# Row products of the convolutions from high and low parts in place of whole fp32 operands

**Profiler page.** One profiled execution on the slowest core, in us unless ns is written; L12 is line 12 of the kernel. 1 busy time (PEld: TensorE's weight loads), 2 busy tenths in 40 slices (PEclk: granted clock), 3 DMA queues, 4 the chain that ended last, 5 costly groups with the idle time before them and its releaser, 6 DMA issues. The chain is left out here.

```text
span 2479.0 us, 72034 instructions
## 1 busy us (share of the span) xinstructions
PE 2435.6 (98%) x20544; PEld 2307.5 (93%) x20544; DVE 2266.0 (91%) x8796; ACT 1673.7 (68%) x5713; POOL 821.4 (33%) x1515
## 2 busy tenths in 40 slices
PE   8999999989999999999999999999999999999998
PEld 7999999989999999999999999999999989999998
DVE  6999888889998888999999899999899989999998
ACT  6998888974444444555555588877787765565555
POOL 1121221111111111343343355555555543333333
PEclk9999999999999999999999999999999999999999
DMA  6333333334233233534434432223322224434432
GB/s 143 74 83 85 85 80 73 82 81 113 68 66 73 64 71 72 145 92 99 104 89 104 113 89 64 64 64 79 70 64 64 70 61 98 106 92 99 104 91 79
DMA packets 636300, 211.73 MB, mean 85 GB/s; under 512 B 513008, under 2 KB 636144, under 8 KB 636144
## 3 DMA queue, kind: packets, MB, share of 16 engines
q1 hardware_dynamic: 636144, 210.19, 35.4%
HBM read 147.20 MB, written 62.91 MB: 85 GB/s over the span
## 5 line engine op out<-in xcount | busy, mean ns | idle before, releaser
L772 ACT ACTIVATE prob<-score,neg_max 128x128 f32<-128x128 f32 x1536 | 595.8, 394 | 70.2 <-DVE neg_max L1058 69.9
L623 PE MATMUL bank<-w_hi,xT_hi 128*128 128x384 f32 x1728 | 598.6, 346 | 0.0
L623 PE MATMUL bank<-w_hi,xT_lo 128*128 128x384 f32 x1728 | 582.4, 337 | 0.0
L623 PE MATMUL bank<-w_lo,xT_hi 128*128 128x384 f32 x1728 | 582.0, 337 | 0.0
L623 PEld LDWEIGHTS bank<-w_lo,xT_hi 128*128 128x128 f32 x1728 | 325.7, 188 | 0.0
L623 PEld LDWEIGHTS bank<-w_hi,xT_hi 128*128 128x128 f32 x1728 | 325.4, 188 | 0.0
L623 PEld LDWEIGHTS bank<-w_hi,xT_lo 128*128 128x128 f32 x1728 | 324.7, 188 | 0.0
L772 ACT ACTIVATION_READ_ACCUMULATOR prob<-score,neg_max 128x1 f32 x1536 | 295.8, 193 | 0.0
L875 ACT ACTIVATE side_hi<-score 128x384 fp32r<-128x384 f32 x192 | 101.0, 526 | 210.7 <-DVE score L1337 210.7
L430 PE MATMUL bank<-xT_hi,w_hi 128*128 128x256 f32 x1152 | 212.6, 293 | 12.2 <-ACT w_hi L693 9.5
L492 PE MATMUL bank<-ident,prob 128*128 128x128 f32 x1536 | 204.6, 277 | 10.8 <-POOL prob L1475 5.4
(11 more groups left out here) (125 smaller groups left out, 6375.5 us busy)
## 6 DMA issues: line engine op xcount, KB each, us to landing
between<-y_out SPq DMA_DIRECT2D x256, 192.0 KB, 1.9
x_in<-between SPq DMA_DIRECT2D x512, 96.0 KB, 3.0
x_res<-between SPq DMA_DIRECT2D x96, 384.0 KB, 3.5
adj_in<-in_adj SPq DMA_DIRECT2D x160, 128.0 KB, 3.2
x_in<-in_x SPq DMA_DIRECT2D x128, 96.0 KB, 3.3
x_res<-in_x SPq DMA_DIRECT2D x32, 384.0 KB, 3.5
out_dram<-y_out SPq DMA_DIRECT2D x64, 192.0 KB, 1.9
w_raw<-in_L_gnn_Wk SPq DMA_DIRECT2D x2, 576.0 KB, 6.3
```

The source lines that it names most:

```text
L623: last = nc.tensor.matmul(dst, xT[a][:, c, g * N:(g + 1) * N], w[b][:, weight, c, :], start=x == 0, stop=x == len(steps) - 1)
L772: last = nc.scalar.activation(prob[g][:, r, m, :], score[g][:, r, m, :], ACT.Exp, bias=neg_max[g][:, hd:hd + 1], scale=-1.0, accum_out=p_s ...
```

**Starting point.**

- median of three runs: 2478.85 us (2478.54 to 2479.03)
- the profiled execution's own time: 2480.69 us
- its span in the trace: 2479.0 us
- granted TensorE clock, mean: 0.995 of full speed
- PE busy: 2435.6 us (98%)
- PEld (weight loads, beside PE) busy: 2307.5 us (93%)
- VectorE busy: 2266.0 us (91%)
- ScalarE busy: 1673.7 us (68%)
- GpSimd busy: 821.4 us (33%)
- row products, line 412, PE: 1152 records, 144.1 us
- projections, line 623, PE: 5184 records, 1763.0 us

**Reference program.**

```python
u = jnp.einsum('bid,bjd->bij', h, h) / temper      # products of the rows with themselves
a = jax.nn.softmax(u, axis=-1)
delta = a * adjacency_matrix
attn = delta / (jnp.sum(delta, axis=-1, keepdims=True) + 1e-10)
hl, hs, hr = h @ wl.T + b_l, h @ ws.T + b_s, h @ wr.T + b_r
ctx = (attn * upper) @ hl + diag(attn)[..., None] * hs + (attn * lower) @ hr
o = relu((ctx - mean) / jnp.sqrt(var + LN_EPS) * g + beta)
```

**Change tried.** The products are taken from `xT_hi` and `xT_lo` in place of `hT`. For each graph the three high-by-high matmuls run first, for both graphs, and then, after the wait for the low part, the six mixed ones of each graph. The wait of VectorE's transposition for the products is taken out. Each matmul has 128 columns.

```diff
-            def products_of_rows(ph, i, g):
-                n = 2 * (i + PAIRS * ph["k"]) + g
-                pe.wait_ge(rows_transposed, i + 1 + PAIRS * ph["p"])
-                hold(pe, dT_ready, n - 1)
-                for c in range(C):
-                    cols = hT[:, c, g * N:(g + 1) * N]
-                    last = nc.tensor.matmul(U_BANKS[g][:, 0:N], cols, cols, start=c == 0, stop=c == C - 1)
-                last.then_inc(u_in_psum, 1)
+            def products_of_rows(ph, i, s):
+
+                n = 2 * (i + PAIRS * ph["k"])
+                hi, lo = xT_hi[s], xT_lo[s]
+                for g in range(2):
+                    pe.wait_ge(xT_hi_ready, i + 1 + PAIRS * ph["p"])
+                    hold(pe, dT_ready, n + g - 1)
+                    cols = slice(g * N, (g + 1) * N)
+                    for c in range(C):
+                        nc.tensor.matmul(U_BANKS[g][:, 0:N], hi[:, c, cols], hi[:, c, cols], start=c == 0, stop=False)
+                for g in range(2):
+                    pe.wait_ge(xT_lo_ready, i + 1 + PAIRS * ph["p"])
+                    cols = slice(g * N, (g + 1) * N)
+                    for c in range(C):
+                        nc.tensor.matmul(U_BANKS[g][:, 0:N], hi[:, c, cols], lo[:, c, cols], start=False, stop=False)
+                        last = nc.tensor.matmul(U_BANKS[g][:, 0:N], lo[:, c, cols], hi[:, c, cols], start=False, stop=c == C - 1)
+                    last.then_inc(u_in_psum, 1)
...
-                        for g in range(2):
-                            products_of_rows(PHASES[ph["p"] + 1], 0, g)
+                        products_of_rows(PHASES[ph["p"] + 1], 0, 0)
...
-                        products_of_rows(ph, i, 0)
-                        products_of_rows(ph, i, 1)
+                        products_of_rows(ph, i, s)
...
-                user, at = previous_rows(ph, j, 1)
-                if user and user["kind"] == "gcn":
-                    dve.wait_ge(u_in_psum, 2 * (at + 1 + PAIRS * user["k"]))
```

**Forecast.** TensorE was taken to bound the kernel: 18 new matmuls at 105 ns (1.89 us) for 12 fp32 records (1.25 us) add 0.64 us per pair, 61 us over 96 pairs, giving 2540 us, range 2462 to 2730.

**Effect.** Change in run time: +2.4%.

The changed kernel takes 2537.93 us (median of four runs, 2536.78 to 2539.18) beside 2478.94 us for the kernel before in the same series (2478.54 to 2483.54). The ratio is 1.0237, with a 95% interval of 1.0225 to 1.0250: 2.4% slower. The profiled span grew from 2479.0 to 2535.6 us, by 56.6 us, at a granted clock of 0.996; the medians are 59.0 us apart.

The account below looks back on a forecast made before the run.

Parts of the forecast that it names:

- TensorE bounds the stage: In a 40 us stretch of the last convolution TensorE is busy 40.00 us, so row products cost in full, 96 pairs.
- The price, 105 ns: Likeliest cost of each of the 18 new 128-column row-product matmuls, read from the transposes of line 520: 1.89 us per pair.
- The sum, 0.64 us more per pair: Row products on TensorE: 18 new matmuls at 1.89 us replace 12 fp32 records at 1.25 us; 61 us over 96 pairs.
- The term of the products: The forecast's row-product cost per pair on TensorE: 1.89 us added, 1.25 us removed, 0.64 us more.
- The lower bound: New row-product matmuls at about 67 ns, near the old cost; at 60 ns, 0.17 us saved per pair, 2463 us.
- The chance of 0.27 for a faster kernel: The prediction's chance that the whole kernel gets faster, beside 0.08 within 0.2% and 0.65 slower.
- The upper bound: New row-product matmuls at four passes, 208 ns each: 3.74 us, 2.5 us more per pair, 2718 us.
- No wait for the low part of the rows: Before the row products VectorE finishes the low part at 2202.01, products start at 2202.06, high ones first: no wait expected.
- The earlier release of the transposition: The next rows' transposition is released earlier, off the path; little gain, as it waits rather for VectorE's own order.

**Why the prediction was right.**

**The main cause.** The change replaces 12 records of fp32 with 18 fp32r matmuls on a TensorE that is busy all the time, and each of them, old or new, takes 112 ns. Six more at 112 ns are 0.67 us per pair, and the stretch with the products grew from 2.16 to 2.83 us. With the six high-by-low matmuls left out it was 2.16 us again and the kernel took 2479.1 us, against 2477.9 us for the kernel before beside it. The price of each new matmul goes with the 128 columns of weights that it loads, and not with the 128 columns that it streams: with half the weight columns the spacing fell from 112 to 60 ns and the kernel took 2462.5 us; with half the streamed columns the spacing stayed at 112 ns and the kernel took 2542.0 us. (Half the weight columns also write half the output partitions; no run parts the two.) What sets the 112 ns of an old fp32 record was not tried.

**TensorE bounds the stage, and its cost is paid in full, once per pair.** Right, within a tenth. The step grew from 13.40 to 14.02 us on average over 94 convolution steps: 0.67 us added between the last context line and the second projection matmul, and 0.05 us given back in the rest of the step. Over 94 steps 0.62 us is 58 us, beside 59.0 us between the medians.

**The price, 105 ns, taken from the 128-column transposes with fresh weights.** Right in kind, that such a matmul costs as much as a full weight-loading record, and a little low in size; it measured 112 ns. The forecast didn't say that the load sets it. The Trainium skill, "TensorE: Matmul & The Clock Gate", section "LDWEIGHTS (loading the stationary operand)", puts a load at the number of weight columns over 1.2, in ns, whatever the number of rows; an estimate from that is 107 ns for 128 columns and 53 for 64. The traces agree, with 112 and 60 ns between matmuls, though at 60 ns a stream of 128 columns may be the limit as well. The Trainium skill, "TensorE: Matmul & The Clock Gate", section "Weight-path perf modes — Fast Weight Load (FWL) and DoubleRow", adds that a fast weight load is on when the weights are 128 columns and the input type is not fp32; at 112 ns for 128 weight columns of fp32r no run here shows one, and none had a type of fewer bits to compare.

**The sum, 0.64 us more per pair.** The term of the products was 1.89 less 1.25 us, and it measured +0.67 us. Both parts were read too low. The old 12 records, put at 104 ns each from the first to the next matmul's recorded start, are spaced 112 ns and cost 1.34 us; that recorded start is 0.03 us after the last of them, and the time turns up before the matmul behind it. The new 18 cost 2.01 us. The two errors, 0.09 and 0.12 us, nearly cancel. By +0.67 us over 96 pairs the rise would be 64 us, and it was 59: no term had the 0.05 us per step that is given back outside the products, whose cause was not tried. Predicted 2540, measured 2537.9 us: that the total is so near is luck, as these errors met.

**The lower bound, 67 or even 60 ns if the loads hide wholly.** This step failed. It took 53 ns off the 120 ns of a 256-column matmul, as if the stream went on setting the price below that width. That slope holds above it, from 120 ns at 256 columns to 174 at 384, but not below: 256, 128 and 64 streamed columns cost 120, 112 and 112 ns, because with 128 weight columns the load is then the longer part. 60 ns was reached only with half the weights. The chance of 0.27 for a faster kernel rested on that reading.

**The upper bound, four passes for narrow matmuls, 208 ns.** It fell: the mixed products are spaced 112 ns at 128 columns and at 64.

**No wait for the low part of the rows.** Right. In the step shown above it was ready 0.65 us ahead of its first use, and TensorE was not idle before the products. With six of the 18 matmuls taken out and all waits kept, the kernel was level with before (ratio 1.0007, 0.9997 to 1.0016), so the new waits and the new order cost at most some tenths of a per cent. VectorE's wait for the products rose from 8.3 to 63.8 us in total and fell back to 24.8 us in that run. It follows from the products' later end and is not the cause of the longer step.

**The earlier release of the transposition gains little.** Right. VectorE's idle time ahead of its 160 transpositions went from 15.2 to 9.6 us in total, on an engine that TensorE holds back.

**What to carry to other kernels.**

Splitting an fp32 matmul into three fp32r ones pays where each weight load is followed by a wide stream. At 384 columns a split matmul is spaced about 175 ns in this kernel (26 of them in 4.51 to 4.60 us), so three take 0.52 us, while a whole fp32 one is two records and takes 0.65 us (lines 649 to 650 in the kernel after). At 128 columns three take 3 times 112 ns and a whole one two records of 112 ns. Before such a change, take the price of the narrow matmul from a row that loads as many weights and not from one that streams a wider operand less the columns, and count instructions with their loads. And take a price from the spacing within a row of like matmuls: where fp32 gives way to fp32r, the first start was recorded 0.03 us after the fp32 record ahead of it, in both kernels, and so too early.

**What the runs showed that I had not expected.**

That the price would be so exactly flat: 112 ns with 64 or 128 streamed columns, at a granted clock of 0.99 to 1.00, and 112 ns for a whole-fp32 record of 128 columns too. Where a product of rows with themselves needs only part of its outputs, cutting the weight side saves (60 ns for 64 columns) and cutting the streamed side does not.

VectorE stands right behind TensorE. With half the weights the stretch with the products is 0.88 us shorter than in the changed kernel, but the step, 13.20 us on average over 94, only 0.82 us under 14.02, and VectorE is busy for 39.26 of 40 us of a stretch of the last convolution. A still cheaper product may therefore bring little; no run tried one.
